# Rows of the first routed tiles multiplied out by TensorE instead of gathered, with all stages placed anew

## What was changed

For the first 6 tiles of phase 0 and the first 4 of phases 1, 2 and 3 there is no gather. VectorE compares each token's place in the tile with the lane numbers, which gives a one-hot matrix of 8 x 128 by 128 per tile (`onehot`). TensorE multiplies the tokens in SBUF by it, in 16 matmuls of 128 columns per tile (`pick_rows`), and the product already is transposed. ScalarE evicts 256 fp32 columns per tile (`pevict`). The other 74 tiles are gathered as before. Half of the splitting of the first FFN weights moves to GpSimd. The units keep their order; the positions of all other stages are new.

```diff
+PICKED = [6, 4, 4, 4]
+OR = 2
+PICKS = [(ph, i) for ph in range(4) for i in range(PICKED[ph])]
+GATHERS = [r for r, u in enumerate(ROUTED) if UNITS[u].i >= PICKED[UNITS[u].ph]]
...
-    ('pos', 0): 2.51, ('idx', 0): 7.01, ('xtr', 0, 0): 7.51, ('tr', 1, 0): 7.52, ('tr', 1, 1): 7.525,
+    ('pos', 0): 1.006, ('pick', 0, 0): 5.506, ('pick', 0, 1): 6.506, ('idx', 0): 8.506, ('pick', 0, 2): 8.507,
...
-    ('gap', 0): 2.57, ('w1_lo', 0): 3.15, ('place', 0): 3.38, ('tiles', 0): 7.11, ('final', 0): 7.21,
+    ('gap', 0): 0.001, ('place', 0): 0.002, ('w1_lo', 0): 0.003, ('w1_lo', 1): 0.004, ('onehot', 0, 0): 0.005,
+    ('w1_lo', 2): 0.007, ('w1_lo', 3): 0.008, ('onehot', 0, 1): 0.009, ('lanes', 0): 0.01, ('final', 0): 0.01,
...
 POOL_AT = {
+    ('w1_lo', 4): 3.3, ('w1_lo', 5): 3.35, ('w1_lo', 6): 3.4, ('w1_lo', 7): 3.45, ('att_pow', 0): 34,
...
 SP_AT = {
-    ('attention',): 0, ('rows', 1): 7, ('load_y', 0): 34, ('rows', 2): 53, ('load_y', 1): 61, ('rows', 3): 83,
+    ('attention',): 0, ('rows', 1): 12, ('load_y', 0): 34, ('rows', 2): 55.53976, ('load_y', 1): 61, ('rows', 3): 83,
...
-ROWS_FROM, WEIGHTS_FROM = [7, 33, 61, 93], [7, 33, 61, 93]
+ROWS_FROM, WEIGHTS_FROM = [7, 33, 61, 93], [7, 33, 60, 93]
...
                 if r == 0:
-                    sp.wait_ge(w1_split, E)
+                    sp.wait_ge(w1_split, E // 2)
+                    sp.wait_ge(w1_split_pool, E // 2)
...
+            def scale(e):
+                pool.wait_ge(w1_loaded[e], 16)
+                pool.tensor_scalar(w1_raw[:, e], w1_raw[:, e], WS, None, ALU.mult).then_inc(w1_scaled, 1)
+
+            def split_lo(e):
+                pool.wait_ge(w1_hi_done, e + 1)
+                pool.tensor_tensor(w1_part(e, 1), w1_raw[:, e].rearrange("p (c f) -> p c f", f=P), w1_part(e, 0),
+                                   ALU.subtract).then_inc(w1_split_pool, 1)
...
+            def pick_rows(ph, i):
+                k = USE[("pick", ph, i)]
+                o = PICKS.index((ph, i))
+                bank_free(pe, k)
+                pe.wait_ge(onehot_ready, o + 1)
+                for t in range(HT):
+                    for part in range(2):
+                        op = pe.matmul(bank(k)[:, part * P:(part + 1) * P], xs[ph % 2][:, t, part * D:(part + 1) * D],
+                                       onehot[:, o % OR, t, :], start=(t == 0 and part == 0), stop=(t == HT - 1),
+                                       skip_group_check=True)
+                op.then_inc(m_ready, 1)
...
+            def evict_picked(ph, i):
+                k = USE[("pick", ph, i)]
+                act.wait_ge(m_ready, k + 1)
+                turned_free(ph, i // 2)
+                act.activation(xgt[:, (ph * PAIRS + i // 2) % XT, i % 2].rearrange("p k d -> p (k d)"), bank(k)[:, 0:2 * P],
+                               ACT.Copy).then_inc(m_done[k % MB], 1)
...
+                chained(dve.tensor_tensor(keys[:, :, :, 0:n].rearrange("p k t j -> p (k t) j"),
+                                          c128[:, 0:n].unsqueeze(1).broadcast_to([P, 2 * HT, n]),
+                                          start[:, :].unsqueeze(2).broadcast_to([P, 2 * HT, n]), ALU.is_equal), ph)
...
+            def one_hot(ph, i):
+                o = PICKS.index((ph, i))
+                if o >= OR:
+                    dve.wait_ge(m_ready, USE[("pick", *PICKS[o - OR])] + 1)
+                dve.tensor_tensor(onehot[:, o % OR].rearrange("p t (l d) -> p t l d", d=2),
+                                  coln16[:, :].rearrange("p (l d) -> p l d", d=2).unsqueeze(1).broadcast_to([P, HT, P // 2, 2]),
+                                  key2[:, ph % 2, i].unsqueeze(2).broadcast_to([P, HT, P // 2, 2]), ALU.is_equal)\
+                    .then_inc(onehot_ready, 1)
```

More of the change, by code:

```diff
@@ L74 @@
[L74 to L78, removed]
@@ L116 @@
-DVE_AT = {
-    ('gap', 0): 2.57, ('w1_lo', 0): 3.15, ('place', 0): 3.38, ('tiles', 0): 7.11, ('final', 0): 7.21,
[L118 to L137, removed]
-    ('gates', 3): 90.73, ('tiles', 3): 90.85, ('comb', 2, 0): 91.62, ('final', 3): 92.98, ('comb', 2, 1): 95.67,
-    ('comb', 3, 0): 131, ('comb', 3, 1): 131.2,}
@@ new lines @@
+    ('pos', 0): 1.006, ('pick', 0, 0): 5.506, ('pick', 0, 1): 6.506, ('idx', 0): 8.506, ('pick', 0, 2): 8.507,
+    ('pick', 0, 3): 10.006, ('pick', 0, 4): 10.007, ('pick', 0, 5): 12.006, ('xtr', 0, 3): 12.007,
+    ('xtr', 0, 4): 12.008, ('xtr', 0, 5): 16.50073, ('xtr', 0, 6): 18.006, ('xtr', 0, 7): 19.506, ('tr', 1, 0): 23.006,
+    ('tr', 1, 1): 23.007, ('tr', 1, 2): 23.008, ('xtr', 0, 8): 23.009, ('xtr', 0, 9): 24.006, ('tr', 1, 3): 24.506,
+    ('logits', 1): 25.006, ('xtr', 0, 10): 26.506, ('pos', 1): 27.506, ('xtr', 0, 11): 28.006, ('pick', 1, 0): 33.506,
@@ new lines @@
+    ('pick', 1, 1): 33.507, ('pick', 1, 2): 33.508, ('idx', 1): 33.509, ('pick', 1, 3): 33.51, ('xtr', 1, 2): 36.506,
+    ('xtr', 1, 3): 37.506, ('turn_w',): 38.006, ('xtr', 1, 4): 38.506, ('att_tr', 0): 42.006, ('xtr', 1, 5): 42.007,
+    ('qk', 0): 43.006, ('att_tr', 1): 43.007, ('xtr', 1, 6): 43.506, ('v', 0): 43.507, ('v', 1): 43.508,
+    ('qk', 1): 43.509, ('xtr', 1, 7): 44.506, ('scores', 0, 0): 44.507, ('scores', 0, 1): 45.15737,
+    ('scores', 1, 0): 47.506, ('scores', 1, 1): 48.006, ('pt', 0, 0): 48.506, ('pt', 0, 1): 49.506,
@@ new lines @@
+    ('pv', 0, 0): 49.507, ('pt', 1, 0): 50.006, ('pv', 0, 1): 50.007, ('pt', 1, 1): 50.506, ('pv', 1, 0): 50.507,
+    ('proj', 0): 50.508, ('pv', 1, 1): 50.509, ('xtr', 1, 8): 50.51, ('xtr', 1, 9): 50.511, ('xtr', 1, 10): 50.512,
+    ('proj', 1): 51.506, ('xtr', 1, 11): 52.506, ('tr', 2, 0): 54.506, ('tr', 2, 1): 54.507, ('tr', 2, 2): 55.506,
+    ('tr', 2, 3): 55.507, ('logits', 2): 56.506, ('pos', 2): 58.506, ('pick', 2, 0): 61.506, ('idx', 2): 62.506,
+    ('pick', 2, 1): 62.507, ('pick', 2, 2): 62.508, ('pick', 2, 3): 62.509, ('xtr', 2, 2): 64.25549,
@@ new lines @@
+    ('xtr', 2, 3): 66.4879, ('xtr', 2, 4): 66.506, ('att_tr', 2): 69.006, ('xtr', 2, 5): 69.506, ('qk', 2): 70.006,
+    ('v', 2): 71.006, ('att_tr', 3): 72.506, ('xtr', 2, 6): 73.00063, ('scores', 2, 0): 73.006, ('qk', 3): 73.007,
+    ('v', 3): 74.006, ('scores', 2, 1): 74.007, ('xtr', 2, 7): 74.008, ('xtr', 2, 8): 74.009, ('xtr', 2, 9): 77.006,
+    ('scores', 3, 0): 77.007, ('scores', 3, 1): 77.506, ('pt', 2, 0): 77.507, ('pv', 2, 0): 78.506,
+    ('xtr', 2, 10): 78.507, ('pt', 2, 1): 78.508, ('pv', 2, 1): 79.506, ('pt', 3, 0): 79.507, ('pt', 3, 1): 80.006,
@@ new lines @@
+    ('proj', 2): 80.007, ('pv', 3, 0): 80.008, ('pv', 3, 1): 80.009, ('xtr', 2, 11): 81.506, ('proj', 3): 82.006,
+    ('tr', 3, 0): 82.007, ('tr', 3, 1): 84.506, ('tr', 3, 2): 86.506, ('tr', 3, 3): 86.507, ('logits', 3): 87.506,
+    ('pos', 3): 89.506, ('idx', 3): 95.006, ('pick', 3, 0): 95.007, ('pick', 3, 1): 95.008, ('pick', 3, 2): 97.006,
+    ('pick', 3, 3): 97.007, ('xtr', 3, 2): 97.008, ('xtr', 3, 3): 98.006, ('xtr', 3, 4): 100.5042,
+    ('xtr', 3, 5): 102.006, ('xtr', 3, 6): 106.006, ('xtr', 3, 7): 107.506, ('xtr', 3, 8): 110.506,
@@ new lines @@
+    ('xtr', 3, 9): 114.506, ('xtr', 3, 10): 116.006, ('xtr', 3, 11): 117.006,}
+ACT_AT = {
+    ('hi_w', 0): 0.006, ('hi_w', 1): 0.007, ('hi_w', 2): 0.008, ('hi_w', 3): 0.009, ('hi_w', 4): 0.01,
+    ('hi_w', 5): 2.006, ('hi_w', 6): 2.007, ('hi_w', 7): 2.008, ('tanh', 0): 4.006, ('pevict', 0, 0): 5.006,
+    ('pevict', 0, 1): 6.006, ('pevict', 0, 2): 8.006, ('pevict', 0, 3): 10.006, ('pevict', 0, 4): 10.007,
+    ('pevict', 0, 5): 12.006, ('xevict', 0, 3): 12.007, ('xevict', 0, 4): 12.008, ('xevict', 0, 5): 16.00073,
+    ('xevict', 0, 6): 18.006, ('xevict', 0, 7): 20.006, ('xevict', 0, 8): 23.006, ('xevict', 0, 9): 24.006,
+    ('xevict', 0, 10): 26.006, ('tanh', 1): 27.506, ('xevict', 0, 11): 28.006, ('pevict', 1, 0): 33.006,
+    ('pevict', 1, 1): 33.007, ('pevict', 1, 2): 33.008, ('xevict', 1, 2): 36.006, ('pevict', 1, 3): 36.007,
+    ('xevict', 1, 3): 37.506, ('w_hi',): 38.006, ('xevict', 1, 4): 38.007, ('att_xn', 0): 40.006,
+    ('att_hi', 0): 41.006, ('att_xn', 1): 41.007, ('xevict', 1, 5): 41.008, ('qk32', 0): 41.506, ('att_hi', 1): 41.507,
+    ('qkhi', 0): 41.508, ('xevict', 1, 6): 41.509, ('qk32', 1): 43.506, ('qkhi', 1): 44.006, ('xevict', 1, 7): 44.007,
+    ('exp', 0): 47.506, ('pt32', 0, 0): 48.006, ('exp', 1): 48.007, ('pt32', 0, 1): 48.008, ('pt32', 1, 0): 49.006,
+    ('pt32', 1, 1): 50.006, ('xevict', 1, 8): 50.506, ('xevict', 1, 9): 50.507, ('xevict', 1, 10): 50.508,
+    ('xn', 4): 51.506, ('xevict', 1, 11): 52.006, ('xn', 5): 53.006, ('tanh', 2): 58.506, ('pevict', 2, 0): 61.006,
+    ('pevict', 2, 1): 62.006, ('pevict', 2, 2): 62.007, ('pevict', 2, 3): 62.008, ('xevict', 2, 2): 63.006,
+    ('xevict', 2, 3): 65.006, ('xevict', 2, 4): 66.506, ('att_xn', 2): 67.506, ('att_hi', 2): 68.006,
+    ('xevict', 2, 5): 69.006, ('qk32', 2): 70.006, ('qkhi', 2): 70.506, ('att_xn', 3): 71.007, ('att_hi', 3): 72.006,
+    ('xevict', 2, 6): 72.99963, ('qk32', 3): 73.006, ('qkhi', 3): 73.007, ('xevict', 2, 7): 74.006,
```

(97 more changed lines are left out.)

62 lines of the change are left out of this document (16 added, 46 removed), and 3 rows, old and new, of the table PE_AT.

## What the kernel has to compute

```python
logits = x_flat @ gate_w.T
probs = softmax(logits); top_w, sel = top_k(probs, 2); top_w = top_w / sum(top_w)
combine = sum(one_hot(sel, E) * top_w[..., None], axis=1)
h = gelu(einsum('th,ehf->tef', x_flat, W1) + b1[None]); y = einsum('tef,efh->teh', h, W2) + b2[None]
out = einsum('teh,te->th', y, combine) + gelu(x_flat @ sW1 + sb1) @ sW2 + sb2

x = x + 0.5 * ffn(layernorm(x))
x = x + attention(layernorm(x))
x = x + 0.5 * ffn(layernorm(x))
```

## Baseline

| | value |
|---|---|
| time, median of 3 | 361.45 us (361.12 to 361.54) |
| profiled execution: own time, span | 363.23 us, 361.5 us |
| PE matmul busy | 294.8 us (82%) |
| ScalarE busy | 236.1 us (65%) |
| GpSimd busy | 203.9 us (56%), of it gathers (L502) 89.9 us and returns (L510) 92.0 us, 92 of each |
| VectorE busy | 174.2 us (48%) |
| mean granted TensorE clock | 0.948 of full speed |
| chain that ended last, by engine | PE 35%, DVE 16%, issue 13%, DMA 12%, ACT 12%, POOL 10% |

### Its profile

How to read it: one execution, slowest core, us unless ns; L and a number is a source line. 1 busy time by engine, 2 the same in 40 slices (tenths; PEclk the granted TensorE clock), 3 DMA queues, 4 the chain that set the end, 5 groups by cost and what they waited for, 6 DMA issues and landing times.

```text
span 361.5 us, 10765 instructions
## 1 busy us (share of the span) xinstructions
PE 294.8 (82%) x3591; PEld 263.6 (73%) x3599; DVE 174.2 (48%) x623; ACT 236.1 (65%) x666; POOL 203.9 (56%) x221
## 2 busy tenths in 40 slices
PE   0693698989858988898992896998999979987990
PEld 0382587979657677898972885888988869976980
DVE  7979504026126488655594528962659730000005
ACT  4980286777427868949851795799495457876640
POOL 6204747777674873608446767762254077777630
PEclk9998599999969999999995899999999999999896
DMA  7791764563463342503318442342221574555114
GB/s 231 250 238 36 251 203 152 176 166 115 165 201 122 104 131 66 160 2 101 116 37 295 131 155 100 114 148 57 76 88 34 175 230 168 200 198 139 54 44 161
DMA packets 39222, 50.51 MB, mean 140 GB/s; under 512 B 5803, under 2 KB 23296, under 8 KB 39170
## 3 DMA queue, kind: packets, MB, share of 16 engines
q1 hardware_dynamic: 33192, 37.73, 30.4%
q0 software_dynamic: 5888, 12.07, 12.8%
q10 hardware_dynamic: 90, 0.03, 0.0%
HBM read 16.32 MB, written 9.18 MB: 71 GB/s over the span
## 4 chain that ended last, share of the span: by engine, by line
PE 35%; DVE 16%; issue 13%; DMA 12%; ACT 12%; POOL 10%; SPq 1%; ACTq 0%; DVEq 0%; POOLq 0%
PE y L624 12%; DMA xg<-xr,from_row 8%; POOL xg L502 5%; POOL yd L510 4%; PE z L588 4%; ACT h L882 3%; PE z L590 3%; PE z L589 3%; PE y L639 3%; PE m L806 2%; ACT xn L919 2%; DVE stage L1257 2%; DVE x L1217 2%; DVE at_lane L1175 2%; PE m L685 1%
## 5 line engine op out<-in xcount | busy, mean ns | idle before, releaser
L882 ACT ACTIVATE h<-z,w_tile 128x128 f32<-128x128 f32 x368 | 105.5, 375 | 37.0 <-PE z L590 35.5
L510 POOL DMA_INDIRECT yd<-ysb,to_row x92 | 92.0, 999 | 59.5 <-ACT ysb L895 41.6
L502 POOL DMA_INDIRECT xg<-xr,from_row x92 | 89.9, 978 | 61.3 <-issue 37.6
L624 PE MATMUL y<-w,h 128*128 x736 | 102.7, 283 | 0.0
L624 PEld LDWEIGHTS y<-w,h 128*128 128x128 f32 x736 | 91.0, 193 | 1.9
L588 PE MATMUL z<-xgt,w_tile 128*128 128x128 f16 x368 | 69.2, 224 | 13.3 <-issue 4.1
L589 PE MATMUL z<-xgt,w_tile 128*128 128x128 f16 x368 | 69.3, 225 | 0.0
L590 PE MATMUL z<-xgt,w_tile 128*128 128x128 f16 x368 | 69.3, 225 | 0.0
L588 PEld LDWEIGHTS z<-xgt,w_tile 128*128 128x128 f16 x368 | 37.0, 100 | 20.3 <-issue 14.6
L939 ACT ACTIVATE xgt<-m 128x512 f16<-128x512 f16 (+1 forms) x48 | 27.6, 589 | 34.2 <-PE m L685 33.7
L1117 DVE SCALAR_TENSOR_TENSOR x<-y,x 128x512 f32<-128x512 f32 x8 | 5.5, 691 | 80.3 <-PE y L644 80.3
(11 more groups left out here) (198 smaller groups left out, 476.9 us busy)
## 6 DMA issues: line engine op xcount, KB each, us to landing
...
xg<-xr,from_row POOLq DMA_INDIRECT x92
yd<-ysb,to_row POOLq DMA_INDIRECT x92, 2.6
...
```

The source lines that it names most:

```text
L502: pool.indirect_dma_start(out=xg[:, r % XR, :], out_offset=None, in_=xr[ph], in_offset=bass.IndirectOffsetOnAxis(ap=from_row[:, ph, i:i + ...
L510: pool.indirect_dma_start(out=yd[ph], out_offset=bass.IndirectOffsetOnAxis(ap=to_row[:, ph, i:i + 1], axis=0), in_=ysb[:, r % YR, :], in_o ...
L624: pe.matmul(to, h32[:, u % HB, c * P:(c + 1) * P], w2[:, bass.ds(e, 1), c, :].rearrange("p a d -> p (a d)"), start=(c == 0), stop=False, s ...
L882: op = act.activation(h32[:, u % HB, cols], z[:, u % 2, cols], ACT.Gelu, bias=bias[:, c:c + 1], scale=1 / WS)
```

## Forecast, written ahead of the run

The prediction took TensorE to bound most routed stretches, with idle holes at each phase's start. From 361.5 us it took 22 us of gain (19 holes, 3 clock) and added 13 us of costs (10 and 3): 352.5 us, between 344 and 362.

## On the chip

The kernel now needs 3.0% less time.

| | before | after |
|---|---|---|
| median, five runs of each | 361.54 us | 352.61 us |
| lowest | 361.12 us | 348.25 us |
| profiled execution: own time, span | 363.23, 361.5 us | 348.25, 346.5 us |

The ratio is 0.970 (95% interval 0.966 to 0.974): faster by 3.0%, or 10.8 us of 361.5. The ratio leaves out executions in a slower state of the chip (376.5 us before, 353.9 us after), and the difference of the medians in the table is 8.9 us. The profiled execution after is the shortest of its five (the others took 350.6 to 353.9 us), so its span shows 15 us less where the medians show 9.

A forecast was written before the change was run, and what follows sets the result against it.

The forecast's parts named there:

- GpSimd's relief: On GpSimd: the change takes away 18 gathers at 1.24 us each, 22 us.
- 19 us of holes: TensorE's idle time at the phases' starts: gross gain of 4 us in phase 0 plus 3 x 5 us.
- Phase 0's start: Start of phase 0: expected 3 to 5 us earlier, with four splits off VectorE and an earlier first weight copy.
- Phases 1 to 3: Starts of phases 1, 2 and 3: each should win 4 to 6 us of TensorE's idle time.
- a gather's flight of 4.7 us: Start of phase 3: this flight lies in the chain, taken as the same TensorE hole as in other phases.
- The clock: TensorE's clock, granted at only 0.90 to 0.95 at the phases' starts: perhaps 3 us of gain.
- TensorE's added work: On TensorE: 16 matmuls for 2 transposes per tile, 14 us over 18 tiles, partly in holes; 10 us charged.
- longer evictions and one-hot work: Evictions on ScalarE and one-hot work on VectorE: a cost of 3 us more.
- the first weight copy of phase 0: Phase 0: issued only at 37.4 us before; it no longer stands behind the storing of phase 1's rows.

## Afterwards

### Why the prediction was right in its time and wrong in part of its sum

The forecast was 352.5 us, in a range of 344 to 362, faster with a chance of 0.78. Measured were 352.6 us. The cause it named is in the main right, and the sum came out by terms that were off in both directions.

**The main cause.** The kernel is 3.0% faster (10.8 us by the ratio, 8.9 by the medians) because the first 6, 4, 4 and 4 tiles of the phases no longer pass through GpSimd's queue, in a schedule made for it. With the multiplied tiles kept and only the 18 spared gathers issued again at the heads of the phases, it took 373.9 us instead of 352.6, a ratio of 1.030 instead of 0.970. By the ratios that is 22 us for 22.5 us of gathers. With all 18 tiles gathered and turned again in the new places (and the turns where I put them) it took 380.0 us, and the waits of TensorE for gathered rows came to 34.4 us instead of 3.4. The schedule is a condition: with the multiplied tiles in the old places the kernel was 1.2% slower than before (369.5 us). The gain is theirs together; neither half shows it alone.

**GpSimd's relief, said to be 18 gathers at 1.24 us, 22 us.** Right in size: the gathers' busy time fell from 89.9 to 73.5 us, and with the 0.30 us between two of them that is some 22 us less. It was no term of the sum, whose 22 us of gain were 19 us of holes and 3 us of clock. What the forecast didn't see is how little of it counts elsewhere. When 18 gathers were left out at the ends of the phases of the kernel before (those tiles computing with wrong rows), it gained 1.5%, 5.3 us of 23: once the gathers are out, GpSimd waits 0.5 to 1.4 us per tile for ScalarE's results. The full worth at the heads was measured in the new places, this quarter in the old ones, so the two differ in more than head and end.

**Phase 0's start, said to be 3 to 5 us earlier.** The first routed product starts at 34.0 us, 7.5 us earlier than at 41.5. The phase ends only 4.0 us earlier (its returned rows are loaded from 92.7 us instead of 96.7), because GpSimd issues its first gather at 37.8 us instead of 31.0 and then has hardly a pause: 40 gathers and returns in 52.6 us, 1.31 us each. Before, it was 46 in 64.3 us. TensorE did not wait for that queue: it was busy for 56.2 of the 58.7 us from its first routed product to that loading. The finished results waited in it. The weight side (four splits on GpSimd, phase 1's rows stored later) is no gain by itself: alone in the kernel before it took a ratio of 1.005, with the first gather 2.1 us later.

**Phases 1 to 3, said to win 4 to 6 us each.** From one loading of returned rows to the next, in the two profiled executions, phase 1 takes 5.0 us less and phase 2 7.2 us less (by another mark the split would be another). That is net of the added multiplications, 4 x 0.9 us a phase. Phase 3 takes 1.2 us more, and this is the step that missed. The forecast took a gather's flight of 4.7 us in the chain for a hole of TensorE like those of the other phases. There was no such hole: between the last routed product of phase 2 and the first of phase 3 (272.0 to 294.2 us) TensorE was busy for 21.4 of 22.2 us, mostly with the shared expert, and it waited 0.9 us for gathered rows there and 1.2 us just behind. In the kernel after it is busy for 24.6 of 26.4 us (254.3 to 280.7), and 1.8 us of that are two multiplications. What phase 3 won, it won on GpSimd: from its first gather to the end of its last return it took 56.6 us instead of 60.4. But that first gather stood 13.8 us behind the loading of phase 2's rows, where it had stood 8.7 us behind it before. These 5.0 us more and 3.8 us less are the 1.2 us.

**The clock, counted as 3 us.** It did come up: the mean granted clock went from 0.948 to 0.992 in the profiled runs. Whether it is a term of the gain stays open. With idle matmuls filling TensorE's waits in the kernel before, the clock in the 10 us from 100 us went from 0.66 to 1.00 and the kernel was 0.3% slower (0.0 to 0.6%), so there it brought nothing that shows. But the idle matmuls also pushed back the first routed product of phase 0 by 1.4 us, and a multiplied tile waits for no gather. With the multiplied tiles in the old places and the weights early, the first two multiplications and the shared work between them took 6.25 us at a mean clock of 0.58; in the kernel after the same work took 3.49 us at 1.00. That is 2.8 us in phase 0, and no run shows how much of it reaches the end.

**TensorE's added work, charged at 10 of 14 us.** Too much. The price of one multiplication is right: 16 matmuls took 0.89 us in the chain, 0.056 us each, seen as 1.05 us from the first start to the last modelled end. The Trainium skill, "TensorE: Matmul & The Clock Gate", part 1, gives 55.6 ns from start to start for 128 columns at the upper clock, and this trace agrees with its 0.056 us. Doing every such multiplication twice added 16 us of TensorE and cost 1.9%, 6.9 us. At that rate, 0.43, the first 14 us cost some 6 us (an estimate from that run; 4 to 8 us by its interval). The 3 us charged for longer evictions and one-hot work were not tried: ScalarE's busy time stayed at 236.1 us, and VectorE's grew by 16.4 us.

**Luck in the sum.** The forecast was a gain of 9.0 us and the measured one is 8.9 or 10.8. The multiplications cost about 4 us less than was charged, and phases 0 to 2 together gave 16.2 us with all costs in it (in the profiled executions, which lie further apart than the medians), where 14 had been forecast before costs. Phase 3 gave nothing of its 5 us. That these errors nearly cancel is luck; the direction is not.

**The step that was left out.** The forecast counted new places only for the first weight copy of phase 0 and took the rest of them as neutral. They are not. A multiplied tile is ready earlier than a gathered one, and everything else that it needs has to come forward with it. In the old places the first weights of phase 2 landed at 195.4 us, since their copies stood behind a load that waited for the last returns of the phase before; in the kernel after, four of them are issued at 174.3 us. Bringing phase 0's and phase 2's weight copies forward took the multiplied tiles in the old places from a ratio of 1.014 to 1.0035. The remaining 3.3% up to the kernel after lie in the places of the other stages, in which alone the two kernels differ. In phase 0 the first routed product came at 43.4 us instead of 34.0: it stood behind three multiplications instead of two and behind the turning of phase 1's tokens, which waited 1.5 us for VectorE, and the first of this work ran at the lower clock. Which stage carries how much of the 3.3% was not tried.
